# Odd heads' products with the inverse written to the other half of the output partitions

## The diff under test

In `tw`, head h writes to partition half c if h is even and to the other half if h is odd. The columns of the bank stay the same. In `y` the one copy becomes two, each of four heads (every second one): the first takes the even heads from half c, the second the odd heads from the other half, both to half c of `Y`.

```diff
@@ tw(u, c), TensorE
         q = each_chunk[c]
         for h in range(HH):
-            ins = pe.matmul(out[q, h * 64:(h + 1) * 64], m.Um[q, u % R_UM, h, :], h8(m.V[:, u % R_V, :])[q, h, :], start=True, stop=True)
+            to = each_chunk[(c + h) % 2]
+            ins = pe.matmul(out[to, h * 64:(h + 1) * 64], m.Um[q, u % R_UM, h, :], h8(m.V[:, u % R_V, :])[q, h, :], start=True, stop=True)
         ins.then_inc(s[f"p_tw{c}"], 1)
@@ y(u, c), ScalarE
-        act.copy(m.Y[q], bank(m.bank[f"tw{c}", u])[q]).then_inc(s[f"y{c}"], 1)
+        for z in range(2):
+            half = slice(64 * ((c + z) % 2), 64 * ((c + z) % 2) + 64)
+            ins = act.copy(h8(m.Y)[q, z::2, :], h8(bank(m.bank[f"tw{c}", u]))[half, z::2, :])
+            if z == 0:
+                own.inc(ins)
+            else:
+                ins.then_inc(s[f"y{c}"], 1)
```

## What the kernel has to compute

```python
def step(S, t):
    k_t, v_t, a_t, b_t = t
    S = S * a_t[:, :, None]
    kTS = jnp.einsum('bd,bde->be', k_t, S)
    S = S + (b_t * k_t)[:, :, None] * (v_t - kTS)[:, None, :]
    return (S, None)
S, _ = jax.lax.scan(step, S, (kc..., vc..., ac..., bc...))
```

## The kernel as it stood

| | before |
|---|---|
| median of 3 runs | 2439.73 us (2427.88 to 2441.15) |
| the profiled execution's own time | 2440.41 us |
| its span | 2438.6 us |
| granted clock, mean | 0.96 |
| TensorE (PE) busy | 2186.7 us, 90% |
| TensorE weight loads (PEld) busy | 1574.8 us, 65% |
| VectorE (DVE) busy | 2006.5 us, 82% |
| ScalarE (ACT) busy | 1300.0 us, 53% |
| GpSimd (POOL) busy | 1418.4 us, 58% |
| between 700 and 2300 us, per 400 us: PE, DVE, ACT, POOL busy | 376.30, 351.85, 236.06, 270.94 us |

### Profiler output for the unedited kernel

How to read it: one execution, slowest core, us unless ns; L and a number is a source line. 1 busy time by engine, 2 the same in 40 slices (tenths; PEclk the granted TensorE clock), 3 DMA queues, 4 the chain that set the end, 5 groups by cost and what they waited for, 6 DMA issues and landing times. The chain is left out here.

```text
span 2438.6 us, 75722 instructions
## 1 busy us (share of the span) xinstructions
PE 2186.7 (90%) x29796; PEld 1574.8 (65%) x29796; DVE 2006.5 (82%) x4069; ACT 1300.0 (53%) x2578; POOL 1418.4 (58%) x2577
## 2 busy tenths in 40 slices
PE   5889558999999999999999999899999999999987
PEld 3666425666666666666666666676666666667766
DVE  5663667889898889889998989888988898898885
ACT  2223146565656565655565565556565656565542
POOL 0100017765766677756765777667665776567772
PEclk9889779999999999999999999999999999999998
DMA  3100021111111111111111111111111110111100
GB/s 114 23 2 18 0 65 61 41 41 47 47 47 38 48 40 47 35 51 47 48 38 47 48 43 44 39 47 47 47 38 47 47 46 29 51 48 47 36 13 6
DMA packets 61359, 102.00 MB, mean 42 GB/s; under 512 B 8958, under 2 KB 35518, under 8 KB 60863
## 3 DMA queue, kind: packets, MB, share of 16 engines
q1 hardware_dynamic: 60302, 94.79, 12.8%
q0 software_dynamic: 704, 2.37, 0.4%
HBM read 94.77 MB, written 2.36 MB: 40 GB/s over the span
## 5 line engine op out<-in xcount | busy, mean ns | idle before, releaser
L626 PEld LDWEIGHTS ps<-work 64*64 64x64 f32 x10240 | 347.2, 135 | 130.8 <-DVE work L1315 89.5
L626 PE MATMUL ps<-work 64*64 64x64 f32 x10240 | 382.6, 222 | 49.1 <-DVE work L1315 48.6
L1834 POOL TENSOR_TENSOR work<-work 128x120 f32<-128x120 f32 (+14 forms) x960 | 374.7, 390 | 75.2
L1832 POOL TENSOR_TENSOR work<-work 128x120 f32<-128x120 f32 (+14 forms) x960 | 334.1, 348 | 75.3
L1452 ACT ACTIVATE work<-ps 128x512 f32<-128x512 f32 x200 | 119.3, 597 | 391.7 <-PE ps L835 391.7
L1847 POOL TENSOR_TENSOR work<-work 128x512 f32<-128x512 f32 x176 | 236.2, 1342 | 129.2 <-DVE work L1413 129.2
L1793 POOL TENSOR_TENSOR work<-work 128x512 f32<-128x512 f32 x64 | 67.1, 1048 | 372.8 <-PE ps L751 372.8
L835 PE MATMUL ps<-xnT,wt 128*128 128x512 f32 x400 | 220.9, 635 | 11.4 <-DVE work L1409 11.4
L825 PE MATMUL ps<-work,wt 128*128 128x512 f32 x400 | 209.5, 606 | 6.7 <-POOL work L1847 6.5
L838 PE MATMUL ps<-xnT,wt 128*128 128x512 f32 x400 | 206.2, 597 | 0.0
L1454 ACT ACTIVATE work<-work,cst 128x512 f32<-128x512 f32 (+3 forms) x248 | 176.5, 712 | 8.0
(11 more groups left out here) (243 smaller groups left out, 5079.1 us busy)
## 6 DMA issues: line engine op xcount, KB each, us to landing
wt<-in_w_mix SPq DMA_DIRECT2D x200, 192.0 KB, 2.4
work<-cw_park SPq DMA_DIRECT2D x64, 256.0 KB, 3.3
work<-cw_park SPq DMA_DIRECT2D x32, 224.0 KB, 3.2
work<-cw_park SPq DMA_DIRECT2D x32, 192.0 KB, 3.0
work<-cw_park SPq DMA_DIRECT2D x32, 160.0 KB, 2.8
work<-cw_park SPq DMA_DIRECT2D x32, 128.0 KB, 3.0
work<-cw_park SPq DMA_DIRECT2D x32, 96.0 KB, 2.8
xres<-in_x SPq DMA_DIRECT2D x4, 512.0 KB, 7.4
```

The lines of the kernel that those rows point to most:

```text
L626: ins = pe.matmul(out[q, h * 64:(h + 1) * 64], lhs[q, h, :], rhs[q, h, :], start=True, stop=True)
L1832: own.inc(pool.tensor_tensor(prod[:, :, 0:k, :], bc(Lsub[:, :, j + 1:16, j], 3, 4), bc(X16[:, :, j, :], 2, k), ALU.mult))
L1834: ins = pool.tensor_tensor(X16[:, :, j + 1:16, :], X16[:, :, j + 1:16, :], prod[:, :, 0:k, :], ALU.subtract)
```

## Measured

The kernel needs nearly the same time, 0.36% more.

| | before | after |
|---|---|---|
| median, 20 runs each | 2439.4 us (2427.88 to 2441.35) | 2445.27 us (2439.87 to 2449.22) |
| ratio after to before, 95% interval | | 1.0036 (1.0025 to 1.0048) |
| span of the profiled execution | 2438.6 us | 2444.6 us |
| granted clock, mean | 0.96 | 0.952 |

The change makes the kernel 0.36% slower. The medians are only 0.24% apart, because the kernel before has two groups of times, 8 of its 20 at 2427.9 to 2433.8 us and 12 at 2439.1 to 2441.4, and the ratio weighs both.

What follows compares the result with a forecast made beforehand. The prediction took TensorE to bound the kernel, with VectorE's order setting the pace in part of the units. Of 58 us at most, 13 went to the copy, leaving 45; a third to a half lost left 28: 2411 us, range 2388 to 2431.

Steps and rivals of the forecast that it cites:

- The product's speed: Products of L760 in `tw`: 0.66 us per call instead of 1.11, as L770 takes; 58 us less at most over 128 calls.
- The copies: Two copies in `y` take some 0.8 us, 0.2 more; second chunk's delays the masked product's eviction, 13 us lost; first has slack.
- How much of TensorE's saving reaches the end: At TensorE's wait for L1315 after the first chunk's product, a third to a half of 45 us is lost: 28 us gained.
- TensorE bounds the kernel: Second layer, where the change acts: TensorE busy about 376 of every 400 us, VectorE 352, ScalarE 236.
- The strongest way to the other side: VectorE's pace nearly everywhere, 0.2 us longer copying on state updates in 128 calls: 26 us more, 2466 us; slower by over 0.5%: 0.05.

## Looking back

### Why the prediction was wrong

Forecast were 2411 us, faster by 1.2%; measured were 2445.27 us, slower by 0.36%.

- **The product's speed: right.** It was read from a product of the same shape that already writes to alternating column halves, as 0.66 us per call instead of 1.11. Measured are 0.71 us (75.2 us for 106 calls; before 117.9 us), 0.40 us less per call. Over 128 calls TensorE saves 51 us.
- **The copies: size right, cost charged too high.** The pair was put at 0.8 us and takes 0.75, against 0.58 for the one. For the second chunk 13 us were charged for it, at the wait of the masked product for the copy of the output banks. That wait rose from 18.7 to 21.8 us over 53 units, 0.06 us per unit instead of 0.2. With the copy split in two and the products left alone the kernel took 2442.05 us, 0.9993 of before (0.9972 to 1.0015); its even units became 1.5 us longer in the sum. But its pair took 0.63 us, since both copies read the same half, so no run shows the price of the full 0.18 us by itself; 4 to 5 us is an estimate from this run.
- **How much of TensorE's saving reaches the end: far too high.** The prediction saw that TensorE and VectorE lean on each other, but took only a third to a half of 45 us as lost and 28 us as gained. In the loop of 56 units the product saves 45 us (0.40 us in each of 112 calls), and the units that gain anything, the even ones, are 10.4 us shorter: about three quarters are lost. The step that failed is the reading of "TensorE busy 376 of 400 us" as "TensorE bounds the kernel". In the odd units nothing arrived. In 34 of 53 units VectorE waited for GpSimd's chain of small steps, and TensorE in turn for VectorE; after the change VectorE waited for it in 47 units, and TensorE had a new wait of 12.4 us ahead of the product itself. That these two engines set the pace in the odd units is read from the waits; no run made them faster.
- **The main cause of the measured outcome is TensorE's clock, a term that the prediction had nowhere and so put at nothing.** In every fourth unit TensorE ends its work early and waits 1.60 us for VectorE's scaling of the turned keys. Before, the granted clock stayed at 1.00 through this wait. With chunk 0's product 0.4 us shorter and a further wait of 0.19 us just ahead, the clock fell to half (1.2 GHz) behind it in 13 of 14 such units; the work that follows took 1.75 and 2.07 us instead of 1.15 and 1.13, and this work is on the path: 1.57 us each, 20.4 us in all. The sum for the loop is 10.4 us gained in the even units, 3.5 us gained because falls that the kernel before has elsewhere cost less, and 20.4 us lost: 6.4 us more. Three small products added inside the wait, which can't move its end, took all 13 falls away: 2429.38 us instead of 2445.27, and 0.9951 of the kernel before (0.9934 to 0.9968), with a loop 19.2 us shorter than the changed kernel's; the ten times (2419.57 to 2431.26) all lie below the twenty of the changed kernel (2439.87 to 2449.22). The same products added to the kernel before, which has no falls there, left its loop as it was (1800.74 and 1800.57 us).
- **The strongest way to the other side was named wrongly.** It was VectorE's pace with the longer copy on the chain of state updates, 2466 us. The pace was indeed not TensorE's in the odd units, but the longer copies can't be the loss: with them in place and the falls gone, the kernel was faster than before (0.9951). The loss came from the clock.
- A slip of naming: L1315 was called a subtraction. It is the scaling of the keys' transposed block; the wait for it was read rightly as 42.7 us.

The two parts of the change were also run alone. For the second chunk alone it gives 2424.58 us, 0.9951 (0.9927 to 0.9976), and its profiled execution has none of the falls; the even units are 6.7 us shorter, the old falls cost 2.6 us less, and the rest of the 12 us fits the spread of the first layer, whose unchanged instructions took 369.3 us in that profile and 381.7 us in that of the kernel before. For the first chunk alone it comes out between 2427.5 and 2453.9 us: an execution of 2431 us had none of the falls and one of 2454 us had 8; the even units are some 3 us shorter.

What exactly tips the clock stays open. It isn't the idle time of the whole unit alone: with chunk 1's change alone TensorE idles 0.65 us ahead of chunk 0's product and 1.60 us after it and kept its clock in the profiled execution, while chunk 0's change alone idles only about 0.2, 0.19 and 1.61 us and can lose it.

### What to carry to other kernels

A high busy share doesn't say that an engine sets the pace; look for who waits for whom in each unit before a saving on it is counted. Making work shorter in front of a wait whose end is set elsewhere gains nothing and can cost TensorE's clock in what comes next, so compare the granted clock stretch by stretch, not its mean, which moved only from 0.96 to 0.952 here. Here a few products of no use inside the wait gave back 19.2 us, more than the 10.4 us that the change itself gained; but the wait has to be long enough for them: behind the loop of this kernel they came with 5.4 us more, 0.7 us of them surely their own. And two loops of equal length don't show that nothing changed: take them apart by units and by clock first, since here a cost of 1.5 us was hidden by a clock that fell less.

### What the runs showed of the hardware that was not expected

- Products of 64x64 that keep to one quarter of the array take 1.11 us per 16 records; with alternating column halves they take 0.71 us, nearly the 0.66 us of the product with the keys, which alternates the same way.
- The granted clock fell to half after waits of only 1.60 us and 0.19 us with more than a microsecond of products between them, and was full again 3.4 us later.
- The same program can have the falls or not: loops of 1790.26 and 1810.74 us with identical instructions (the change for chunk 0 alone).
- A copy out of PSUM into other partitions than it reads (64x256, 365 ns) takes as long as one that stays in its own (364 ns in the kernel with the copies alone). But a pair of them does not: when the second copy reads the same half as the first, it starts 0.26 us after it and the pair takes 0.63 us; when it reads the other half, it starts 0.39 us after it and the pair takes 0.75 us.
